# Second feed-forward stage in the same block as the attention: its preparation beside the last pair of heads, its first two gates within the attention's tail

**Trace summary.** One profiled execution on the slowest core, in us unless ns is written; L12 is line 12 of the kernel. 1 busy time (PEld: TensorE's weight loads), 2 busy tenths in 40 slices (PEclk: granted clock), 3 DMA queues, 4 the chain that ended last, 5 costly groups with the idle time before them and its releaser, 6 DMA issues. The chain is left out here.

```text
span 2067.1 us, 47387 instructions
## 1 busy us (share of the span) xinstructions
PE 2002.2 (97%) x14400; PEld 1892.7 (92%) x14400; DVE 1641.2 (79%) x3849; ACT 1312.6 (63%) x3222; POOL 1095.0 (53%) x1072
## 2 busy tenths in 40 slices
PE   6989999999999999999999999999999999999778
PEld 6979999999999999999999999999999999998668
DVE  7877788888887878888888878788888888787675
ACT  5756666666666666666666666666666666666453
POOL 4475555655555555556555555555565555554043
PEclk9999999999999999999999999999999999999989
DMA  5752211111222111111321111113131111111053
GB/s 183 267 170 66 52 51 51 46 48 46 78 67 71 38 43 51 51 51 47 88 80 44 46 51 38 43 51 90 52 90 46 45 38 46 51 39 42 27 192 110
DMA packets 106106, 143.81 MB, mean 70 GB/s; under 512 B 10577, under 2 KB 71505, under 8 KB 105425
## 3 DMA queue, kind: packets, MB, share of 16 engines
q1 hardware_dynamic: 103248, 135.96, 22.9%
q10 hardware_dynamic: 2816, 7.34, 1.1%
HBM read 71.96 MB, written 20.97 MB: 45 GB/s over the span
## 5 line engine op out<-in xcount | busy, mean ns | idle before, releaser
L1157 ACT ACTIVATE probs<-ps_s,neg_max 128x512 f32<-128x512 f32 (+3 forms) x768 | 443.2, 586 | 248.3 <-DVE neg_max L1285 248.3
L1085 POOL TENSOR_TENSOR qk_lo<-qk_raw,qk_hi 128x512 fp32r<-128x512 f32 x256 | 327.8, 1291 | 456.9 <-ACT qk_hi L1141 456.8
L1164 ACT ACTIVATE pt_hi<-ps_s 128x512 fp32r<-128x512 f32 (+3 forms) x768 | 350.2, 495 | 323.5 <-PE ps_s L1452 320.5
L1292 DVE TENSOR_TENSOR pt_lo<-ps_s,pt_hi 128x512 fp32r<-128x512 f32 (+3 forms) x768 | 403.3, 553 | 174.0 <-ACT pt_hi L1164 168.0
L1452 PE MATMUL ps_s<-idn,probs 128*128 128x128 f32 x2304 | 339.3, 274 | 3.2 <-ACT probs L1157 3.1
L1444 PE MATMUL ps_s<-qk_hi 128*128 128x512 f32 (+3 forms) x768 | 284.5, 370 | 2.9 <-ACT v_raw L1130 1.9
L1452 PEld LDWEIGHTS ps_s<-idn,probs 128*128 128x128 f32 x2304 | 266.8, 140 | 17.6 <-ACT probs L1157 4.6
L1463 PE MATMUL ps_c<-pt_hi,v_hi 128*128 128x512 f32 (+3 forms) x768 | 264.8, 345 | 2.1 <-DVE pt_lo L1292 2.1
L1463 PE MATMUL ps_c<-pt_lo,v_hi 128*128 128x512 f32 (+3 forms) x768 | 265.9, 346 | 0.0
L1463 PE MATMUL ps_c<-pt_hi,v_lo 128*128 128x512 f32 (+3 forms) x768 | 265.1, 345 | 0.0
L1444 PE MATMUL ps_s<-qk_lo,qk_hi 128*128 128x512 f32 (+3 forms) x768 | 263.2, 343 | 0.0
(11 more groups left out here) (138 smaller groups left out, 5691.8 us busy)
## 6 DMA issues: line engine op xcount, KB each, us to landing
qk_raw<-rot SPq DMA_DIRECT2D x256, 128.0 KB, 2.3
qk_raw<-qk_raw SPq DMA_DIRECT2D x128, 128.0 KB, 2.2
raw_q<-in_L_attn_Wq_dram SPq DMA_DIRECT2D x33, 256.0 KB, 2.7
raw_k<-in_L_attn_Wk_dram SPq DMA_DIRECT2D x33, 256.0 KB, 2.5
raw_v<-in_L_attn_Wv_dram SPq DMA_DIRECT2D x32, 256.0 KB, 2.5
x<-x SPq DMA_DIRECT2D x16, 512.0 KB, 3.8
raw_o<-in_L_attn_Wo_dram SPq DMA_DIRECT2D x31, 256.0 KB, 2.7
ffn_gu_raw<-_L_ffn_gate_up_proj_dram SPq DMA_DIRECT2D x8, 512.0 KB, 7.4
```

The lines of the kernel that those rows point to most:

```text
L1085: pool.tensor_tensor(qk_lo[:, kind, h, toks], qk_raw[:, kind, h, toks], f(qk_hi[:, kind, h, toks]), ALU.subtract).then_inc(qk_lo_done, 1)
L1157: act.activation(probs[:, s % 2, P * first_block(s, c):P * first_block(s, c) + k], ps_s[score_bank(ci)][:, 0:k], ACT.Exp, bias=neg_max[:, ...
L1164: act.activation(pt_hi[i // 4][:, first_block(s, c):first_block(s, c) + k // P, P * (i % 4):P * (i % 4) + P], ps_s[score_bank(ci)][:, 0:k] ...
L1292: dve.tensor_tensor(pt_lo[i // 4][:, at[0], at[1]], ps_s[score_bank(ci)][:, 0:k].rearrange("p (j q) -> p j q", q=P), f(pt_hi[i // 4][:, at ...
```

**Old kernel.**

| what | us |
|---|---|
| time, median of 3 runs (lowest, highest) | 2067.31 (2067.28, 2068.54) |
| the profiled execution's own time | 2068.93 |
| its span in the trace | 2067.1 |
| busy in the span: TensorE (PE) | 2002.2 (97%) |
| VectorE | 1641.2 (79%) |
| ScalarE | 1312.6 (63%) |
| GpSimd | 1095.0 (53%) |

**Task.**

```python
x = x + 0.5 * ffn(layernorm(x), gate_up_proj, down_proj)   # stage 1
x = x + attention(layernorm(x), Wq, Wk, Wv, Wo)            # stage 2: 16 heads of 128, causal, rotary
x = x + 0.5 * ffn(layernorm(x), gate_up_proj, down_proj)   # stage 3, same weights as stage 1

def ffn(x, gate_up_proj, down_proj):
    x4 = x.reshape(B, G, E, H)                              # B, 256, 4, 256
    gu = einsum('bgeh,ehd->bged', x4, gate_up_proj)
    gate, up = gu[..., :I], gu[..., I:]
    return einsum('bgei,eih->bgeh', silu(gate) * up, down_proj).reshape(B, N, H)
```

**Patch.** Stage 3 no longer has a block of its own. Its code is a new function `last_stage`, whose parts are called from the attention's programs. Its tensors lie in SBUF space that the attention has done with by then (`LAST_AT`), and the tables `STATS` to `DOWN_LO` say in which of the last pair's steps each part is done. The input load waits for the last rotation, and the weight load for the last value projection. ScalarE takes the weights' high parts in steps 3 to 8, the layer norm of the first batch in steps 9 and 10 and the high parts of the four groups of transposes in steps 11 to 14. VectorE takes statistics in steps 2 to 5, low parts of the gate weights in steps 7 to 10, and those of the transposes in steps 11 to 14. TensorE does four groups of four transposes in steps 11 to 14, the first gate-and-up product ahead of the tail's first output fill, and the second behind the tail's context. The transposes of the last pair use one of the two fill banks, so the output fills of the last pair all use the other, and each waits until the one before it has been added. Lines that are left out are the semaphores, the helpers that are as they were in the first stage, and the bodies of the loops.

```diff
+OWN_BYTES = {"rot2": 4096, "w": 16384, "axt": 16384, "ax": 8192, "msk": 2048, "asmall": 512}
...
+LAST_AT = {"gu_raw": ("axt", 0), "gu_hi": ("rot2", 0), "gu_lo": ("gu_raw", 0), "dn_raw": ("dn_raw", 0), "dn_hi": ("dn_hi", 0),
+           "dn_lo": ("x_in", 0), "x_in": ("xn", 0), "xn": ("axt", 0), "xt_hi": ("axt", 8192), "xt_lo": ("dn_raw", 0),
+           "x_out": ("gu_hi", 0), "sig": ("gu_hi", 8192), "silu_g": ("gu_hi", 12288), "inner": ("gu_lo", 0),
+           "in_hi": ("gu_lo", 4096), "in_lo": ("gu_lo", 8192)}
...
+FIRST_TURN = FILL_BANKS[1]
+LAST_T, LAST_G, LAST_U, LAST_Y = (0, 7), (1, 3), (2, 4), (6, 5)
...
     def fill_bank(kind, idx, m, final=False):
         if final:
-            return ps_f[idx % 2]
+            return ps_f[0]
...
             if kind == "final":
-
+                behind["loads"]()
...
                 sp.wait_ge(x_out[c], 16 * B)
...
+                if kind_of_body == "final":
+                    behind["step"](s)
...
+                if kind_of_body == "final":
+                    behind["step"](s)
...
+            behind["first"]()
             ctx_high(NPAIR, 0)
+            behind["main"]()
...
                 if s in OUT_FILLS and s not in QKV_FILLS:
                     out_step(n, b, s, kind_of_body)
...
+                if kind_of_body == "final":
+                    behind["step_end"](s)
...
             pairs(dve, body)
             add_out(NPAIR, 0, True)
             add_out(NPAIR, 1, True)
+            behind["first"]()
             ctx_low(NPAIR, 0)
             add_out(NPAIR, 2, True)
             add_out(NPAIR, 3, True)
+            behind["main"]()
         return {"scale_q": scale_q, "products": products, "main": main}
...
             if w == 0 and n < NPAIR:
                 pe.wait_ge(v_raw_done, 4 * n + 4)
-            pe.wait_ge(out_added, 8 * n + max(w - 1, 0 if n < NPAIR else -1) + OUT_ADDED_CREDIT)
+            pe.wait_ge(out_added, 8 * n + w + OUT_ADDED_CREDIT)
...
                 if kind_of_body == "first" and s == 4:
...
             n = NPAIR
+            pe.wait_ge(pt_lo_done, NCHUNK * n - 3 + PT_LO_DONE_CREDIT)
+            behind["first"]()
             for w in range(2):
                 pe.wait_ge(ctx_lo_done, 4 * n + CTX_LO_DONE_CREDIT)
                 bank_free_alone(n, w)
                 fill_out(w, True)
             pe.wait_ge(pt_lo_done, NCHUNK * n + PT_LO_DONE_CREDIT)
             context(1, 1, range(8))
+            behind["second"]()
             for w in range(2, 4):
                 pe.wait_ge(ctx_lo_done, 4 * n + 1 + CTX_LO_DONE_CREDIT)
                 bank_free_alone(n, w)
                 fill_out(w, True)
+            behind["main"]()
         return {"fill_ahead": fill_ahead, "main": main}
...
+    def turn_bank(n, j):
+        return ps_t[j % 2] if n else banks[FIRST_TURN]
...
+    GATE_HI = {3: 0, 4: 1, 5: 2, 6: 3}
+    DOWN_HI = {7: (0, 1), 8: (2, 3)}
+    NORMAL = {9: 0, 10: 1}
+    TURN = {11: 0, 12: 1, 13: 2, 14: 3}
+    STATS = {2: 0, 4: 1}
+    MOMENTS = {3: 0, 5: 1}
+    GATE_LO = {7: 0, 8: 1, 9: 2, 10: 3}
+    DOWN_LO = {8: 0, 9: 1, 10: 2, 11: 3}
...
+        def loads():
+            sp.wait_ge(att["rot_done"], 8 * NPAIR)
+            sp.sem_inc(sp_own, 1)
+            for c in range(NCH):
+                sp.dma_start(x_in[:, c], by_token(src, 0)[:, c]).then_inc(x_loaded[c], 16)
+            sp.wait_ge(att["v_filled"], 4 * NPAIR)
+            sp.sem_inc(sp_own, 1)
+            for e in range(E):
+                sp.dma_start(gu_raw[:, e], gate_up[e].rearrange("(k p) n -> p k n", p=P)).then_inc(gu_in[e], 16)
+            for e in range(E):
+                sp.dma_start(dn_raw[:, e], down[e].rearrange("(k p) n -> p k n", p=P)).then_inc(dn_in[e], 16)
+            sp.wait_ge(att["scored"], NCHUNK * NPAIR)
+            sp.sem_inc(sp_own, 1)
+            for e in range(E):
+                load_residual(0, e)
...
+        def step(s):
+            if s == 0:
+                pool.memset(mhalf[:, :], -0.5).then_inc(half_set, 1)
+                pool.wait_ge(half_set, 1)
+            if s in MOMENTS:
+                root(0, MOMENTS[s])
+            if s in DOWN_LO:
+                if DOWN_LO[s] == 0:
+                    for w, more in (("q", 2), ("k", 2), ("v", 1), ("o", 0)):
+                        pool.wait_ge(att["raw_in"][w], 16 * (NPAIR + more))
+                    pool.wait_ge(att["w_lo_done"], W_BEFORE + 4 * (NPAIR - 1) + 1)
+                split_down(DOWN_LO[s])
+        def main():
+            for c in range(NCH):
+                root(1, c)
+            inner_low(0, 0)
+            for k in range(B):
+                for e in range(E):
+                    if not (is_last(k) and e == E - 1):
+                        inner_low(E * k + e + 1, (e + 1) % E)
+                    if e in (0, 2) and k + 2 < B:
+                        root(k + 2, e // 2)
+        return {"step": step, "main": main}
...
+        def fetch_input(b, c, n):
+            act.wait_ge(xn_done, n)
+            act.wait_ge(att["x_out"][c], 16 * (b + 1))
+            act.sem_inc(act_own, 1)
+            act.dma_start(x_in[:, c], by_token(src, b)[:, c]).then_inc(x_loaded[c], 16)
...
+        def step(s):
+            if s in GATE_HI:
+                if GATE_HI[s] == 0:
+                    for g in range(4):
+                        act.wait_ge(att["shifted"][g], 32 * NPAIR)
+                    act.wait_ge(att["qk_filled"], 8 * NPAIR)
+                    act.wait_ge(att["w_lo_done"], W_BEFORE + 4 * (NPAIR - 1))
+                split_gate_up(GATE_HI[s])
+            if s in DOWN_HI:
+                act.wait_ge(att["v_lo_done"], 2 * NPAIR)
+                for e in DOWN_HI[s]:
+                    split_down(e)
+            if s in NORMAL:
+                act.wait_ge(gu_lo_done, NORMAL[s] + 1)
+                normalise(0, NORMAL[s])
+            if s in TURN:
+                j = TURN[s]
+                if j < 2:
+                    fetch_input(1, j, j + 1)
+                act.wait_ge(gu_lo_done, E)
+                turn_in_hi(0, (j,))
+        def first():
+            sigmoid(0, 0)
+            normalise(1, 0)
+            inner_high(0, 0)
...
+        def body(k):
+            for e in range(E):
...
+                if more:
+                    sigmoid(n + 1, (e + 1) % E)
+                if e in (0, 2) and not is_last(k):
+                    act.wait_ge(gu_done, E * k + e + 2)
...
+        def main():
+            for c in range(NCH):
+                fetch_input(2, c, 3 + c)
+            for k in range(B):
...
+        def step(s):
+            if s in STATS:
+                input_stats(0, STATS[s])
+            if s in MOMENTS:
+                input_mean_var(0, MOMENTS[s])
+                input_moments(0, MOMENTS[s])
+            if s in GATE_LO:
+                if GATE_LO[s] == 0:
+                    dve.wait_ge(att["qk_lo_done"], QK_BEFORE + 8 * (NPAIR - 1) + 4)
+                split_gate_up(GATE_LO[s])
+        def step_end(s):
+            if s in TURN:
+                if TURN[s] == 0:
+                    dve.wait_ge(dn_lo_done, E)
+                turn_in_lo(0, (TURN[s],))
+        def first():
+            silu(0, 0)
+            make_inner(0, 0)
+            for c in range(NCH):
+                input_stats(1, c)
+                input_mean_var(1, c)
+                input_moments(1, c)
...
+        def body(k):
+            for e in range(E):
+                n = E * k + e
+                if not (is_last(k) and e == E - 1):
+                    silu(n + 1, (e + 1) % E)
...
+                add_y(n, k, e)
+        def main():
+            normalise_second(1)
+            for k in range(B):
+                body(k)
+        return {"step": step, "step_end": step_end, "first": first, "main": main}
...
+        def turn_in(n, js):
+            pe.wait_ge(xn_done, 2 * n + 2)
+            for j in js:
+                if n == 0 and j:
+                    pe.wait_ge(xt_lo_done, j)
+                elif n > 1 or j > 1:
+                    pe.wait_ge(xt_lo_done, 4 * n + j - 1)
+                kt, e0 = PARTS[j]
+                for i in range(4):
+                    e, c = e0 + i // 2, i % 2
+                    last = pe.transpose(turn_bank(n, j)[:, P * i:P * i + P], xn[:, c, e, P * kt:P * kt + P], idn[:, :])
+                last.then_inc(xt_turned, 1)
...
+        def gate_up_of(n, e, turned_before):
+            pe.wait_ge(xt_lo_done, turned_before)
+            if n < E:
+                pe.wait_ge(gu_lo_done, e + 1)
+            if n >= 2:
+                pe.wait_ge(inner_done, n - 1)
+            for out, col in ((ps_g, 0), (ps_u, I)):
...
+        def down_of(n, e):
+            pe.wait_ge(inner_lo, n + 1)
+            if n >= 2:
+                pe.wait_ge(y_added, n - 1)
+            else:
+                pe.wait_ge(att["out_added"], 8 * NPAIR + 4 + OUT_ADDED_CREDIT)
+            if n < E:
+                pe.wait_ge(dn_lo_done, e + 1)
+            for c in range(NCH):
...
+        def step(s):
```

(54 more changed lines are left out.)

236 lines of the change are left out of this document (added).

**Effect.** Faster: a run takes 0.51% less time than it did.

The changed kernel takes 2057.06 us (median of 6 runs, 2056.02 to 2060.91) against 2067.89 us before (6 runs, 2067.28 to 2070.1). The ratio is 0.9949, with a 95% interval of 0.9938 to 0.996: 10.5 us faster, between 8 and 13. The profiled executions have spans of 2054.6 us and, before, 2067.1 us, a difference of 12.5 us.

The account below looks back on a forecast made before the run. Where the change acts, nothing was taken as bound by TensorE's work. The third gate starting 17.3 us sooner, plus about 2.5 us of clock, sums to 20 us less: 2047 us, range 2037 to 2057.

Parts of the forecast that it names:

- The gap and the tail: Between attention's last matmul and third gate: preparation and two gates leave the path; third gate about 6.5 us behind attention's old end.
- The two waits for the single output bank: In the tail, output fills sharing one bank wait for each other's addition, about 1.2 us twice.
- The last pair: Attention's last pair lengthens by 7 us from moved-in work, transposes, hand-overs and the single output bank; the least certain term.
- The hand-overs of the new transposes: In steps 11 to 14 of the last pair; no size of their own, counted within the pair's 7 us.
- The amount of work: Some 12 us of work on each of VectorE and ScalarE move into the last pair, leaving VectorE nearly full.
- The clock: TensorE no longer pauses for long, so part of the clock lost in 1980 to 2000 returns, about 2.5 us.
- The other side: Fixed-order VectorE and ScalarE make last-pair steps wait for TensorE or loads, over 28 us; 2073 us; chance of slower 0.04.

**Why the prediction was right in its direction and wrong in its size.**

The forecast was 2047 us with a range of 2037 to 2057; the kernel took 2057.06. The sum was to be 20 us, the measured gain is 10.5 to 10.8 us, and 12.5 between the two traces. What set the outcome: the stretch behind the attention's last pair of heads lost 23.0 us up to the third gate, and that pair itself took 12.8 us back, 5.8 more than was forecast for it. 5.1 of the 12.8 us hung on a single choice, the place of the new transposes in TensorE's steps: with them at the end of the step and nothing else changed, the pair was 5.1 us shorter. (The kernel's time fell by only 1.5 us with this move, 2055.54 against 2057.06, which is within the scatter of the runs; the rest was lost outside the pair.)

**The gap and the tail (right, 1.2 us too good).** The forecast said that preparation, the first gate and the second gate leave the path, and that the third gate would start 6.5 us behind the old end of the attention, 19.3 us behind the last transposes of probabilities (at 1944.64 us, with the attention's end at 1957.4). Measured were 20.54 us, instead of 43.56. The two waits for the single output bank were priced at 1.2 us each and measured 1.06. The part that was missed is a wait of 2.16 us ahead of the last two output fills. The second gate was to fill the 1.41 us wait that stood there. But ScalarE takes the context's high part only behind the next batch's layer norm, for which it waited itself until 1970.67, so that the wait was longer than before even with the gate in front of it. With the context's part put first in ScalarE's program (and the transposes at the end of the step), this wait was gone and the third gate came 19.4 us behind the last transposes of probabilities.

**The last pair (the step that failed).** The forecast put 7 us on the pair, for some 12 us of added work on each of two engines, 2 us of transposes, the hand-overs and the single output bank together, and called it the least certain term. It measured 12.8 us: 4.4 from step 2 to step 9 and 8.4 from step 9 to step 15. The hand-overs of the new transposes were sized far too small: their place ahead of the pair's own transposes cost 5.1 us by itself, and with them behind, the pair grew by 7.75 us, close to the 7 that were forecast. The amount of work was estimated well (12 us on each of VectorE and ScalarE; the windows show 11.4 and 11.0 us more).

- In steps 2 to 9 the load counts. VectorE is busy 24.4 of 27.6 us there. When VectorE did its four weight splits twice, 5.7 us of work made the pair 5.6 us longer, and when ScalarE did its own twice, 3.8 us made it 3.2 us longer; the kernels took 2063.8 and 2062.6 us. Both traces had a lower granted clock in these steps (0.84 and 0.89 instead of 0.94), which has been worth up to 1.8 us in the same program, so most of the work is passed on, but how much exactly stays open. Over the whole pair VectorE is idle for 21% of the time and ScalarE for 29%, and still had little slack to give. A wait of 1.38 us of VectorE for GpSimd's splits stands in these steps too and was not tried apart.
- In steps 9 to 15 the order counts. The new transposes stood ahead of the transposes of probabilities in TensorE's program and waited there for ScalarE's layer norm (2.31 us, in step 11) and for VectorE's low part of the group before (2.10 and 1.11 us, in steps 12 and 14), since all groups share one bank; and the high and the low part that free it stood at the end of ScalarE's and VectorE's steps. From step 11 to step 14 the transposes of probabilities came 5.1 us apart instead of 3.5. Putting the new ones behind them took steps 9 to 15 from 25.3 to 20.2 us, in two kernels alike; 3.0 of the 5.1 us lay ahead of step 11, and about 1.2 us were matmuls that ran at the higher clock level. Taking the new transposes out of the pair altogether left 18.8 us, against 16.9 before the change. The single output bank, put alone into the kernel before, gave 0.7 us of that.

The Trainium skill (PSUM — Partial Sum Buffer, Engine vs sequencer instructions) states that the queues of ScalarE, VectorE and GpSimd are strictly first in, first out, and that matmuls start and complete in program order. The trace agrees: `ctx_hi`, whose input was there at about 1969.4 us, came at 1973.17 behind a layer norm that began at 1970.67, and the transposes of probabilities stood 2.1 to 2.3 us behind others that waited.

**The clock (right, 0.6 us too good).** The forecast gave 2.5 us back for the clock. From the third gate to the end the kernel took 76.97 us instead of 78.90, at a granted clock of 0.98 instead of 0.93: 1.9 us. This gain is not a stable one: with the new transposes moved alone, the third gate came 0.5 us later behind the last transposes of probabilities and the rest took 78.70 us at 0.95, so 2.2 of the 5.1 us gained in the pair were lost again, and that kernel still took 2055.5 us. With the wait of 2.16 us taken away too, the rest took 76.80 us at 0.97, and the kernel 2051.8 us. Why the lower level fell where it did in each is not shown. The Trainium skill (TensorE: Matmul & The Clock Gate, What's actually happening) says that the throttled state is the default and that activity releases it, with 1.2 and 2.4 GHz as its two levels. The trace agrees: before the change the granted clock is 0.50 from 1960 to 1970 us, where TensorE does nothing, and matmuls of 256 columns come either 0.12 or 0.21 us apart.

**The other side.** The rival, 28 us or more lost in the pair to parts that wait for TensorE or loads in a fixed order, named the mechanism that did act; the pair's whole growth was 12.8 us. (Its price of 2073 us does not follow from 28 us: by the forecast's other terms, 28 us in the pair instead of 7 would give about 2068.) Of loads there was no sign: no wait in the pair ended with a transfer.

Summed up: 20 us forecast, less 5.8 for the pair, 1.2 for the tail and 0.6 for the clock, is 12.4, nearly the 12.5 by which the two spans differ. The medians differ by 10.8 us, and 12.4 lies within the interval of their ratio (8 to 13 us).

**What to carry to other kernels.**

When idle-looking engines are to take on the next stage's work, price two things apart: the work itself, which the chain through these engines passed on for the most part here, and the place of each hand-over. Put a piece that waits for another engine behind what the step's own chain needs, and look for the buffer (here one PSUM bank) whose release ties one step's start to the last one's end. And do not count time saved ahead of a run of short waits as saved until the waits are gone too, for TensorE's clock may take it back.

**What the runs showed of the hardware.**

- In the changed kernel's last pair and tail TensorE never waited longer than 2.31 us at a time, and still went to its lower level. In the tail it took 0.21 us instead of 0.12 us for a matmul of 256 columns from 1977.00 to 1980.19 us, behind waits of 2.16 and 1.06 us, and with the transposes moved from 1971.42 to 1978.14, behind a wait of 2.16. But the same waits did not always have this effect: behind waits of 1.40 and 0.6 us the first gate ran at the higher level in one trace and from 1956.59 to 1959.79 at the lower one in another.
- The same program of steps 2 to 9 took 27.6 us at a mean clock of 0.94 in two traces, and 29.3 and 29.0 us at 0.83 and 0.82 in two others: up to 1.8 us between executions of identical work.
- VectorE's weight split of 1024 columns, 1.22 us before the change, took 1.21 to 1.69 us in the pair. The two long ones (1.69 and 1.63 us, from 1927.08 and 1930.62) began while GpSimd ran its own splits (four in 7.00 us from 1926.40, where three in a row had taken 3.79 us in the kernel before). It is no fixed effect: with the context's high part put first, the third split also began beside GpSimd's (1931.94, within 6.96 us from 1927.44) and took 1.31 us. This was only seen side by side, not tried apart.
